# Attention maxima read as one 1024-key tile instead of two 512-key halves

**Profile.** How to read it: one execution, slowest core, us unless ns; L and a number is a source line. 1 busy time by engine, 2 the same in 40 slices (tenths; PEclk the granted TensorE clock), 3 DMA queues, 4 the chain that set the end, 5 groups by cost and what they waited for, 6 DMA issues and landing times.

```text
span 530.2 us, 14340 instructions; the slowest of 8 cores (527.7 to 530.2 us)
## 1 busy us (share of the span) xinstructions
PE 466.2 (88%) x5272; PEld 273.1 (52%) x5272; DVE 338.0 (64%) x562; ACT 383.5 (72%) x705; POOL 312.7 (59%) x171
## 2 busy tenths in 40 slices
PE   2999989999898999998517989989999989999986
PEld 1352565557554666556202524755566546665562
DVE  2677695787768857612677676865774777572235
ACT  4656778888787987986615476877888869877750
POOL 7444576558654886564532464666477548866540
PEclk9999999999999999999959999999999999999998
DMA  7700140000000300100000100200000002000004
GB/s 219 238 22 1 29 134 3 21 21 3 2 10 17 117 2 2 61 2 2 0 1 11 31 1 22 61 3 1 22 23 1 2 21 63 3 1 2 1 3 158
DMA packets 10115, 17.74 MB, mean 33 GB/s; under 512 B 1344, under 2 KB 5440, under 8 KB 10048
## 3 DMA queue, kind: packets, MB, share of 16 engines
q1 hardware_dynamic: 10048, 16.83, 10.9%
HBM read 10.50 MB, written 2.10 MB: 24 GB/s over the span
## 4 chain that ended last, share of the span: by engine, by line
PE 66%; DVE 11%; ACT 10%; issue 10%; POOL 1%; DMA 1%; DVEq 0%; ACTq 0%; SPq 0%; POOLq 0%
PE g_bank L581 23%; PE m_bank L599 9%; PE s_bank L635 8%; PE s_bank L636 8%; PE o_bank L654 4%; PE o_bank L655 4%; PE o_bank L656 4%; DVE maxes L991 4%; ACT p_hi L874 3%; ACT p_f L873 3%; PE o_bank L689 2%; DVE w_lo L943 1%; PE g_bank L689 1%; DMA x_f<-x 1%; PE s_bank L719 1%
## 5 line engine op out<-in xcount | busy, mean ns | idle before, releaser
L485 POOL TENSOR_TENSOR p_lo<-p_f,p_hi 128x1024 f16<-128x1024 f32 x126 | 270.1, 2145 | 157.1 <-ACT p_hi L874 156.8
L991 DVE TENSOR_REDUCE maxes<-m_bank 128x1 f32<-128x512 f32 x256 | 170.2, 687 | 57.3 <-PE m_bank L599 55.4
L873 ACT ACTIVATE p_f<-s_bank 128x512 f32<-128x512 f32 x256 | 154.1, 602 | 66.3 <-PE s_bank L636 61.7
L874 ACT ACTIVATE p_hi<-s_bank 128x512 f16<-128x512 f32 x256 | 154.1, 602 | 0.0
L599 PE MATMUL m_bank<-k_a,q_a 128*128 128x512 f16 (+1 forms) x256 | 90.5, 379 | 15.9 <-DVE maxes L991 11.1
L635 PE MATMUL s_bank<-q_a,k_a 128*128 128x512 f16 x256 | 97.1, 379 | 6.3 <-ACT p_hi L874 3.6
L654 PE MATMUL o_bank<-v,p_hi 128*128 128x65 f16 x960 | 99.5, 194 | 0.2 <-issue 0.2
L655 PE MATMUL o_bank<-v,p_hi 128*128 128x64 f16 x960 | 99.6, 193 | 0.0
L656 PE MATMUL o_bank<-v,p_lo 128*128 128x65 f16 x960 | 99.2, 193 | 0.0
L636 PE MATMUL s_bank<-q_b,k_b 128*128 128x512 f16 x256 | 96.9, 378 | 0.0
L654 PEld LDWEIGHTS o_bank<-v,p_hi 128*128 128x128 f16 x960 | 88.5, 97 | 8.2 <-issue 0.5
(11 more groups left out here) (147 smaller groups left out, 683.2 us busy)
## 6 DMA issues: line engine op xcount, KB each, us to landing
w_in<-w_qkv SPq DMA_DIRECT2D x5, 768.0 KB, 6.0
x_f<-x SPq DMA_DIRECT2D x4, 512.0 KB, 7.8
proj_in<-w_proj SPq DMA_DIRECT2D x4, 512.0 KB, 5.8
k_b<-k_a SPq DMA_DIRECT2D x16, 128.0 KB, 2.3
q_a<-q_a SPq DMA_DIRECT2D x16, 128.0 KB, 2.2
out<-y SPq DMA_DIRECT2D x8, 256.0 KB, 2.2
y<-w_qkv SPq DMA_DIRECT2D x2, 768.0 KB, 14.3
w_in<-w_qkv SPq DMA_DIRECT2D x4, 192.0 KB, 6.2
```

The source lines that it names most:

```text
L485: pool.tensor_tensor(p_lo[:, u % 2, mt:mt + 2, :], p_f32[:, j % RING, :].rearrange("p (t n) -> p t n", t=2), p_hi[:, u % 2, mt:mt + 2, :], ...
L873: act.activation(p_f32[:, j % RING, half_cols(T % 2)], s[:, :], ACT.Exp, scale=EXP_SCALE)
L874: act.activation(p_hi[:, u % 2, T % MT, :], s[:, :], ACT.Exp, scale=EXP_SCALE).then_inc(p_made, 1)
L991: dve.tensor_reduce(maxes[:, h, mh, nt:nt + 1], m[:, :], AX.X, ALU.max).then_inc(max_read, 1)
```

**Old kernel.**

| what | us |
|---|---|
| time, median of 3 (range) | 531.91 (531.56 to 531.95) |
| time of the profiled execution | 531.73 |
| its span (slowest core; cores 527.7 to 530.2) | 530.2 |
| TensorE busy in the span | 466.2 (88%) |
| ScalarE busy | 383.5 (72%) |
| VectorE busy | 338.0 (64%) |
| GpSimd busy | 312.7 (59%) |
| from 110 to 166 us: TensorE, ScalarE, VectorE, GpSimd busy of 56.00 | 51.07, 44.42, 41.92, 34.69 |

**Computes.**

```python
def _L0_conv_ref(x, w_qkv, w_proj, gamma, beta):
    ...
    attn = jnp.einsum('bhdn,bhdm->bhnm', q, k) * scale
    attn = jax.nn.softmax(attn, axis=-1)
    out = jnp.einsum('bhnm,bhdm->bhdn', attn, v)
    ...
    # projection, GroupNorm of the result, then "+ x"

def _L1_conv_ref(x, norm_w, norm_b, qkv_w, qkv_b, proj_w, proj_b):
    h = group_norm(x, norm_w, norm_b)
    qkv = conv1x1(h, qkv_w, qkv_b)
    ...
    attn = jax.nn.softmax(jnp.einsum('bhci,bhcj->bhij', q, k) * scale, axis=-1)
    h = jnp.einsum('bhij,bhcj->bhci', attn, v).reshape(B, C, H, W)
    h = conv1x1(h, proj_w, proj_b)
    return x + h
```

**Change tried.** The two banks become one PSUM tile of 1024 columns. A maximum is now two matmuls (one for each bank) that signal once, and one VectorE reduction over 1024 columns that writes the row maximum directly; the join is gone. TensorE may start a maximum only when the one before it has been read. The maxima of a head are now 8 items dealt over 13 slots (before, 16 items over 7 to 14 slots), so a slot holds at most one.

```diff
--- before.py
+++ after.py
@@ -40,11 +40,11 @@
 
 QK_FIRST = (3, 1, 1)
 OPEN_V_FROM = 2
-OPEN_MAX_SLOTS = (0, 4)
-B_SLOTS = ((5, 12), (1, 12), (0, 12), (0, 10))
-SHIFT_B = (12, 12, 12, 12)
-A_SLOTS = ((15, 28), (13, 27), (13, 27))
-SHIFT_A = (28, 28, 27)
+OPEN_MAX_SLOTS = (0, 2)
+B_SLOTS = ((3, 13), (1, 13), (0, 13), (0, 13))
+SHIFT_B = (13, 12, 12, 12)
+A_SLOTS = ((16, 29), (14, 28), (14, 28))
+SHIFT_A = (28, 28, 28)
 TURN_SLOTS = (None, (14, 16), (13, 15), (10, 11))
 V_SLOTS = ((16, 25), (16, 30), (18, 30))
 LAST_V_SLOTS = (0, 5)
@@ -52,7 +52,7 @@
 SUM_SLOTS = {2: 0, 3: 1, 5: 2, 7: 3}
 LAST_SUM_SLOTS = {29: (0,), 30: (1,), 31: (2, 3)}
 OPEN_WEIGHT_ACTS = {8: 0, 9: 1, 10: 2, 12: 3}
-OPEN_WEIGHT_MAXIMA = {1: 0, 3: 1, 5: 2, 7: 3}
+OPEN_WEIGHT_MAXIMA = {0: 0, 1: 1, 2: 2, 3: 3}
 X_SUM_PAIR = 3
 X_SUM_SLOTS = {18: 0, 20: 1, 22: 2, 24: 3}
 X_SQUARE_SLOTS = {13: 0, 17: 1, 21: 2, 25: 3}
@@ -119,12 +119,12 @@
     maxima = []
     for L in range(LAYERS):
         for part in range(2):
-            maxima += [("max", L, 0, 0, nt, mh) for nt in range(part * QT, (part + 1) * QT) for mh in range(2)]
+            maxima += [("max", L, 0, 0, nt) for nt in range(part * QT, (part + 1) * QT)]
             maxima += [("shift", L, 0, 0, part)]
         for p in range(PAIRS):
             for q, h in ((p, 1), (p + 1, 0)):
                 if q < PAIRS:
-                    maxima += [("max", L, q, h, nt, mh) for mh in range(2) for nt in range(MT)] + [("shift", L, q, h, 0)]
+                    maxima += [("max", L, q, h, nt) for nt in range(MT)] + [("shift", L, q, h, 0)]
     MAX_INDEX = {m: n for n, m in enumerate(maxima)}
     SHIFTS = {m: n for n, m in enumerate(m for m in maxima if m[0] == "shift")}
 
@@ -133,20 +133,20 @@
         looks = p < PAIRS - 1
         maxes = {t: [] for t in range(SLOTS)}
         first, to = B_SLOTS[p]
-        for n in range(2 * MT):
-            maxes[first + n * (to - first) // (2 * MT)].append(("max", p, 1, n % MT, n // MT))
+        for n in range(MT):
+            maxes[first + n * (to - first) // MT].append(("max", p, 1, n))
         maxes[SHIFT_B[p] + 1].append(("shift", p, 1, 0))
         products = {t: [] for t in range(SLOTS)}
         evict = {t: [] for t in range(SLOTS)}
         if p == 0:
             first, to = OPEN_MAX_SLOTS
             for n, t in enumerate(range(first, to)):
-                maxes[t].append(("max", 0, 0, MT - QT // 2 + n // 2, n % 2))
+                maxes[t].append(("max", 0, 0, MT - QT // 2 + n))
             maxes[to + 1].insert(0, ("shift", 0, 0, 1))
         if looks:
             first, to = A_SLOTS[p]
-            for n in range(2 * MT):
-                maxes[first + n * (to - first) // (2 * MT)].append(("max", p + 1, 0, n % MT, n // MT))
+            for n in range(MT):
+                maxes[first + n * (to - first) // MT].append(("max", p + 1, 0, n))
             maxes[SHIFT_A[p] + 1].append(("shift", p + 1, 0, 0))
             for n in range(3 * CT):
                 products[QK_FIRST[p] + n].append((("qk", p + 1, n // 3), 4 * (n % 3), 4 * (n % 3) + 4))
...
@@ -269,7 +268,7 @@
         minus_half = sb("minus_half", [P, CT], F32)
 
         s_bank = [bank("s_bank0"), bank("s_bank1")]
-        m_bank = [bank("m_bank0"), bank("m_bank1")]
+        m_banks = ctx.enter_context(nc.psum_tensor("m_banks", [P, 2 * COLS], F32))
         o_bank = [bank("o_bank0"), bank("o_bank1")]
         g_bank = [bank("g_bank0"), bank("g_bank1")]
         open_bank = {Q0: o_bank[0], Q1: o_bank[1], K0: g_bank[0], K1: g_bank[1], "v": s_bank[1]}
@@ -291,7 +290,6 @@
         k_copied = [sem(f"k_copied{h}") for h in range(2)]
 
         max_made, max_read = sem("max_made"), sem("max_read")
-        rows_joined = sem("rows_joined")
         shift_placed = [sem("shift_placed0"), sem("shift_placed1")]
         late_shift_placed = sem("late_shift_placed")
 
@@ -586,18 +584,19 @@
 
                 what, L, p, h, *rest = item
                 n = MAX_INDEX[item]
-                if n >= 2:
-                    pe.wait_ge(max_read, n - 1)
-                m = m_bank[n % 2]
+                if n:
+                    pe.wait_ge(max_read, n)
+                m = m_banks
                 if what == "shift":
-                    pe.wait_ge(rows_joined, SHIFTS[item] + 1)
                     pe.transpose(m[:, 0:P], full_rows, ident).then_inc(max_made, 1)
                 else:
-                    nt, mh = rest
+                    nt, = rest
 
                     rows = slice(0, P) if p else own(h)
-                    pe.matmul(m[:, :], q_a[rows, p % 2, h, nt * P:(nt + 1) * P], k_a[rows, p % 2, h, half_cols(mh)],
-                              start=True, stop=True).then_inc(max_made, 1)
+                    for mh in range(2):
+                        last = pe.matmul(m[:, half_cols(mh)], q_a[rows, p % 2, h, nt * P:(nt + 1) * P],
+                                         k_a[rows, p % 2, h, half_cols(mh)], start=True, stop=True)
+                    last.then_inc(max_made, 1)
 
             def turn(L, p, half):
 
@@ -709,7 +708,8 @@
                 terms = [t for j in range(QT) for t in v_terms(0, j)]
                 run, done = len(terms) // QT, 0
                 for n in range(2 * QT):
-                    maximum(("max", L, 0, 0, n // 2, n % 2))
+                    if n % 2 == 0:
+                        maximum(("max", L, 0, 0, n // 2))
                     if n < CT:
                         open_products(L, Q1, n)
                     for k in range(len(terms) * max(0, n + 1 - OPEN_V_FROM) // (2 * QT - OPEN_V_FROM)):
@@ -727,9 +727,9 @@
                 pe.wait_ge(const_ready, 1)
                 maximum(("shift", L, 0, 0, 0))
                 pe.wait_ge(open_act, L * ACTS + OPEN_ACT[("high", Q1, 0)] + 1)
-                rest = range(2 * QT, 2 * MT - OPEN_MAX_SLOTS[1])
+                rest = range(QT, MT - OPEN_MAX_SLOTS[1])
                 for n in rest:
-                    maximum(("max", L, 0, 0, n // 2, n % 2))
+                    maximum(("max", L, 0, 0, n))
                     a = size // 2 + (n - rest.start) * (size // 2) // len(rest)
                     products(("v", L, 0, 1), a, size // 2 + (n + 1 - rest.start) * (size // 2) // len(rest))
 
@@ -740,10 +740,8 @@
                         T = p * SLOTS + t
                         scores(L, T)
                         for m in maxes[t]:
-                            if m == ("max", p + 1, 0, 0, 0):
+                            if m == ("max", p + 1, 0, 0):
                                 pe.wait_ge(q_copied[0], 16 * (L * PAIRS + p + 2))
-                                pe.wait_ge(*free(("qk", L, p + 1, 2)))
-                            if m == ("max", p + 1, 0, 0, 1):
                                 pe.wait_ge(*free(("qk", L, p + 1, 3)))
                             maximum(of_layer(L, m))
                         if p and t in TURN_SLOTS[p]:
...
...
@@ -981,23 +979,14 @@
                 what, L, p, h, *rest = item
                 n = MAX_INDEX[item]
                 dve.wait_ge(max_made, n + 1)
-                m = m_bank[n % 2]
+                m = m_banks
                 if what == "shift":
                     tiles, slot = (MT, h) if p or h else (QT, 2 * rest[0])
                     dve.tensor_scalar(shift_rows[0:tiles, slot, :], m[0:tiles, 0:P], -1.0 / SHIFT_UNIT, SHIFT_BONUS,
                                       ALU.mult, ALU.add).then_inc(max_read, 1)
                 else:
-                    nt, mh = rest
-                    dve.tensor_reduce(maxes[:, h, mh, nt:nt + 1], m[:, :], AX.X, ALU.max).then_inc(max_read, 1)
-
-            def join_rows(item):
-
-                _, L, p, h, part = item
-                t = slice(0, MT) if p or h else slice(part * QT, (part + 1) * QT)
-                target = row_max if p or h else row_max[:, 0:QT]
-                dve.wait_ge(max_read, MAX_INDEX[item])
-                dve.tensor_reduce(target, maxes[:, h, :, t].rearrange("p m t -> p t m"), AX.X, ALU.max)\
-                    .then_inc(rows_joined, 1)
+                    nt = rest[0] if p or h else rest[0] % QT
+                    dve.tensor_reduce(row_max[:, nt:nt + 1], m[:, :], AX.X, ALU.max).then_inc(max_read, 1)
 
             def divide(L, u):
 
@@ -1017,14 +1006,13 @@
                 for it, h in open_lows:
                     dve.wait_ge(open_act, L * ACTS + OPEN_ACT[("high", it, h)] + 1)
                     qk_low(L, 0, *open_part(it), h, open_bank[it]).then_inc(open_low, 1)
-                for n in range(2 * QT):
-                    read_maximum(("max", L, 0, 0, n // 2, n % 2))
+                for n in range(QT):
+                    read_maximum(("max", L, 0, 0, n))
                     if L == 0 and n in OPEN_WEIGHT_MAXIMA:
                         weights_low((QKV, 0, 1), OPEN_WEIGHT_MAXIMA[n])
-                join_rows(("shift", L, 0, 0, 0))
                 read_maximum(("shift", L, 0, 0, 0))
-                for n in range(2 * QT, 2 * MT - OPEN_MAX_SLOTS[1]):
```

(14 more changed lines are left out.)

**After the run.** Change in run time: +6.6%.

The changed kernel takes 566.78 us (median of 4, 565.75 to 568.11) against 531.91 us: 1.066 times the time, 95% interval 1.0645 to 1.0677. The forecast was 538 us, 525 to 548; the direction was right and the size was far off.

The account below looks back on a forecast made before the run. The prediction took TensorE to bound the kernel where the change acts. From 531.9 us it subtracted 7 us of saved waits and added 13 us of new waits, giving 538 us, range 525 to 548.

Parts of the forecast that it names:

- TensorE is the bound, VectorE's saving counts only through its waits: Steady stretch: TensorE busy 51.07 of 56.00 us; VectorE's some 20 us less work counts only through TensorE's waits, 14.8 us at most.
- The hold of a tile is 1.8 us from its second matmul: Maxima without double buffer: a tile is taken about 0.38 + 0.11 + 1.21 + 0.1 = 1.8 us from its second matmul's start.
- New waits of 13 us where tiles lie in neighbouring slots: Two or three neighbouring pairs a head, 14 heads, 0.3 to 1.1 us each: some 16 us, a quarter hidden, 13 us counted.
- Saved waits of 7 us: Of TensorE's 14.8 us waits for reader, shift rows and join, 7 us saved; much comes behind evictions and weight parts, which stay.
- evictions that "add a little": An eviction of 1.5 us ahead of VectorE's read of a maximum adds a little to the new waits, 13 us counted.
- The rival, 523 us with VectorE's queue shorter: Shorter VectorE queue removes nearly all 14.8 us; ScalarE paces light slots, 5 us new waits: 523 us; faster by over 0.2%: 0.27.

Follow-up runs that it names:

- both mendings: Changed kernel with maxima read in halves, each bank released by its own read, and the next pair's first maxima one slot later: 544.94 us.
- The kernel with halves: Changed kernel, new dealing and order kept, but each maximum read in two 512-column halves, each bank released by its own read, halves joined: 552.93 us.

**Why the prediction had the direction and missed the size.**

**The main cause.** TensorE bounds this kernel, and the change takes away its right to make one maximum while the one before is still being read, since both PSUM banks now belong to one tile. Its waits for the reader rose from 11.1 to 27.9 us. That the lost double buffer costs time by itself is shown from both sides: with each bank released by its own read again, and all else of the change kept, the kernel took 552.9 us instead of 566.8; and the old kernel with nothing changed but that TensorE waits for both banks took 586.5 instead of 532.5 us. It is the largest single part, not the whole: 20 of the 35 us do not come back with the double buffer. The second part is that a maximum over all keys must wait for the last of them: started one slot later, the kernel took 556.4 us, and with both mendings 544.9 us. The 12.8 us that are then left go with the new opening of a layer, the first pair's slots and the clock, which were not separated further. All of it hangs on how long VectorE is busy with a tile: with 512 instead of 1024 columns read (0.69 us instead of 1.22) and everything else as changed, the kernel took 535.2 us, only 2.7 us over the old one. That run also takes 68 us of work from VectorE, so it does not say how much is the shorter hold and how much the shorter queue.

**TensorE is the bound, VectorE's saving counts only through its waits.** Right. VectorE read maxima for 156.6 instead of 170.2 us, and the kernel became slower.

**The hold of a tile is 1.8 us from its second matmul.** Right: two tiles can start no closer than 2.07 us (35.39 and 37.46 us in the trace), less the 0.22 us between the two matmuls is 1.85 us. A slot of attention took about 1.62 us in the old kernel.

**New waits of 13 us where tiles lie in neighbouring slots.** About the right size. 23 waits, 13.5 us in all, came behind a read that VectorE had begun as soon as the tile was made, so they are the hold alone. Part of that is luck: 4.4 us of them fall in the dealing of a layer's opening, which the sum did not count.

**Saved waits of 7 us, and evictions that "add a little".** This step failed. It took the waits behind VectorE's other work as something that stays, at 7.8 us of the old 14.8, and added next to nothing to them. Measured, the waits behind a late read are 14.4 us, and with the waits for the shift rows and the transpose 17.9 us, 10 us more than the forecast left. VectorE takes its work in order, and between two reads there can be an eviction and a weight part, 4.2 us before the read at 171.06 us of the trace. With two buffers TensorE is one item ahead and such a delay is partly absorbed (1.9 us waited at that place before); with one it is passed on (2.6 us). These waits are the ones the double buffer was for. Behind a weight part alone TensorE waited 13.9 us in 12 places, where it had waited 7.8 us in 6.

**Why the weight parts are so late.** In attention, a weight part of 384 columns took 0.53 to 0.57 us when GpSimd was splitting no exponentials, but every one of 0.8 us or more began while a split of about 2.1 us was running and ended 0.41 to 0.55 us after the split did. 20 of 32 were held in this way in the changed kernel, 13 in the old one. So VectorE's waits were also a matter of what GpSimd did at the moment; why the new order meets the splits more often was not tried.

**What the sum left out: the start of the next pair's maxima.** The old order took all tiles of the first key half before the second, so the first eight maxima needed only the first half of k. A tile over 1024 keys needs both, and the last eviction ends in the slot in which the tile is due: TensorE waited 9.3 us in six places for it. The condition is in the diff, as a deleted line. With the maxima one slot later these waits vanished and the kernel took 556.4 us, 10.4 us less.

**What the sum left out: the clock.** TensorE's own work took 8.1 us more for the same instructions. In the changed kernel the granted clock went from 2.4 to 1.2 GHz in attention, for some 24 us in all, where the old kernel had it full: after TensorE was busy for only 4.94 of 8 us from 35 to 43 us, it stood at 0.50 from 43 to 49 us, and only 14 matmuls passed in 6 us where the old kernel passed 24. With the tile read to half, the same stretch kept the full clock (it fell in two other places of attention). With each bank released by its own read it fell here all the same, so this fall cannot be put on the missing double buffer alone. That waits bring the clock down is borne out by the later start: with the waits for the eviction gone, the clock fell in two places of attention instead of six and TensorE was busy for 467.7 instead of 474.3 us. But the same waits do not always do it: a wait of 2.62 us ended at 177.00 us in the first layer, after TensorE was busy for 4.39 of 7 us, and the clock stayed full; its twin in the second layer ended at 457.58 us, after 4.98 of 7.6 us, and the clock was at half from 458 us on. Over the 32 spans of four runs of the changed kernel, the cores with the lower mean clock tend to have the longer spans (0.959 with 566.6 us, 0.972 with 560.2 us in the profiled execution). The Trainium skill, "TensorE: Matmul & The Clock Gate", section "A second HAM failure mode: psum-queue depth-cycling", tells of a kernel in which short, frequent pauses between matmul groups, with PSUM banks cycled, make the clock go back and forth. This trace agrees: no wait for a maximum was longer than 2.6 us, and yet the clock fell in six places of attention or its start, from 42 to 476 us.

**The rival, 523 us with VectorE's queue shorter.** It failed at its premise: the change hardly shortened the queue. VectorE's total fell by 3.6 us of 338.0, since the parts of the weights took longer (28.6 instead of 23.3 us for one group of them). Where the reads were really cut, by 68 us, the waits for the reader did fall, to 9.1 us.

**The difference is accounted for.** Against the old kernel: reader +16.8, eviction +9.3, shift rows and transpose -0.2, TensorE busy +8.1, in all 34.0 of the 36.4 us between the two spans. Against the forecast of 538 us: 10.6 us more of the waits that it had counted (31.4 instead of 20.8), 9.3 for the eviction and 8.1 of busy time make 566 us, where 566.8 were measured.

**What to carry to other kernels.**

Merging two buffers into one larger tile saves the consumer's fixed cost (here 2 x 0.687 to 1.223 us a tile) and takes from the producer the right to be one ahead; when the producer is the bound, price not only the regular cadence but every other item that can stand in front of the consumer's read. Spreading the items thinner makes the second buffer worth less and does not replace it: it was worth 54 us in the old dealing and 14 in the new one, and the new dealing and order cost 20 us of their own. When a merged item needs all of its inputs, look for the wait on the last of them, and look at the granted clock wherever a chain of small waits leaves the bound engine idle for a third of a stretch.

**What the runs showed of the hardware.**

One reduction over 1024 columns of PSUM took 1223 ns, over 512 columns 691 ns: 1.04 ns a column and some 160 ns that does not depend on the columns. From the end of a read to the start of the matmul that waits for it there were 0.14 us (35.25 to 35.39 us). VectorE's making of a weight part, two inputs in SBUF, did not run beside GpSimd's split of exponentials: begun at 168.38 us, 0.03 us after a split of 2.13 us, it took 2.65 us, where with no split running it took 0.68 us. TensorE's clock fell in attention though no wait was over 2.6 us; at half clock, from 43 to 49 us, neighbouring matmuls of 512 columns started 0.43 us apart instead of 0.22. The Trainium skill, "PSUM — Partial Sum Buffer", section "Summary: rules for kernel authors", says to guard PSUM by bank, a reader working in another bank than the running matmul. The kernel with halves does that inside one two-bank tile, and its matmul started at 33.68 us in one bank while VectorE, from 33.56 us on, read the other: that both banks belong to one tile did not keep the two engines apart.
